# A feed-forward pass whose loops take eight groups a turn in place of four

**Profiler page.** One profiled execution on the slowest core, in us unless ns is written; L12 is line 12 of the kernel. 1 busy time (PEld: TensorE's weight loads), 2 busy tenths in 40 slices (PEclk: granted clock), 3 DMA queues, 4 the chain that ended last, 5 costly groups with the idle time before them and its releaser, 6 DMA issues. The chain is left out here.

```text
span 6294.9 us, 122405 instructions
## 1 busy us (share of the span) xinstructions
PE 5222.4 (83%) x24185; PEld 3430.6 (54%) x24185; DVE 5191.7 (82%) x22411; ACT 3432.4 (55%) x8453; POOL 3334.7 (53%) x3183
## 2 busy tenths in 40 slices
PE   4999979999996999999478888886999999999400
PEld 2555556666665888888356666663444444444200
DVE  5999957777775888888688888877999999999676
ACT  3666656666663333333199999993455544554200
POOL 1222277777772777777567777763444444444200
PEclk8999989999997888888688888898999999999755
DMA  6999966766663444444233333322222222222599
GB/s 208 357 363 359 366 187 215 214 207 208 207 210 105 144 144 142 142 143 145 78 83 89 89 89 88 88 71 88 95 95 98 97 95 95 98 97 95 218 402 392
DMA packets 781616, 1055.16 MB, mean 168 GB/s; under 512 B 230869, under 2 KB 387196, under 8 KB 781260
## 3 DMA queue, kind: packets, MB, share of 16 engines
q1 hardware_dynamic: 670956, 835.86, 39.5%
q0 software_dynamic: 82080, 164.62, 9.2%
q10 hardware_dynamic: 28224, 51.39, 2.1%
HBM read 494.48 MB, written 573.46 MB: 170 GB/s over the span
## 5 line engine op out<-in xcount | busy, mean ns | idle before, releaser
L1745 PE MATMUL f_pH<-f_hT,F1T 128*128 128x512 f32 x1568 | 706.4, 593 | 0.0
L1751 PE MATMUL f_pF<-f_GT,F2T 128*128 128x512 f32 x1568 | 705.4, 592 | 0.0
L1666 POOL TENSOR_TENSOR f_r<-f_vu,half 128x4 f32<-128x4 f32 x196 | 199.6, 1018 | 792.5 <-DVE f_vu L95 792.5
L507 ACT ACTIVATE g_signs<-g_pF,g_FB 128x392 f32<-128x392 f32 x784 | 454.0, 586 | 273.9 <-PE g_pF L469 269.9
L1778 ACT ACTIVATE f_GT<-f_pH,fb 128x512 f32<-128x512 f32 x784 | 538.8, 687 | 100.7 <-PE f_pH L1745 98.5
L225 POOL DMA_INDIRECT e_XX<-tab_x,e_IB x392 | 418.6, 1068 | 170.4 <-issue 130.5
L2293 POOL TENSOR_TENSOR rstd<-vpe,half 128x4 f32<-128x4 f32 x196 | 205.2, 1047 | 570.6 <-DVE vpe L95 570.6
L225 POOL DMA_INDIRECT g_XS<-tab_xx,g_IB x392 | 405.3, 1034 | 155.0 <-issue 121.9
L1270 POOL DMA_INDIRECT tab_z<-e_O,e_OB x392 | 406.8, 1038 | 149.5 <-issue 146.4
L849 POOL DMA_INDIRECT tab_x<-g_O,g_OB x392 | 405.1, 1034 | 144.7 <-issue 143.2
L225 POOL DMA_INDIRECT g_XD<-tab_xx,g_IB x392 | 411.6, 1050 | 124.0 <-issue 121.6
(11 more groups left out here) (476 smaller groups left out, 16109.0 us busy)
## 6 DMA issues: line engine op xcount, KB each, us to landing
tab_xx<-X SPq DMA_DIRECT2D x196, 512.0 KB, 4.7
tab_st<-g_ST SPq DMA_DIRECT2D x196, 272.0 KB, 3.1
X<-in_x SPq DMA_DIRECT2D x196, 256.0 KB, 4.6
tab_h<-H1N SPq DMA_DIRECT2D x196, 256.0 KB, 4.5
tab_x<-X SPq DMA_DIRECT2D x196, 256.0 KB, 4.7
tab_z<-g_zero SPq DMA_DIRECT2D x98, 512.0 KB
f_X<-tab_x SPq DMA_DIRECT2D x196, 256.0 KB, 2.7
f_Z<-tab_z SPq DMA_DIRECT2D x196, 256.0 KB, 2.9
```

Source lines behind the costliest of these rows:

```text
L507: act.activation(signs[:, i], pF[0:EP, 0:T], ACT.Sign, bias=FB[:, st.wslot, t, 2 + i:3 + i], scale=-1.0, accum_out=raw[:, st.slot, t, i:i ...
L1745: nc.tensor.matmul(pH[c][:, :], k.F1T[:, c], hT[:, st.slot % 2], start=True, stop=True).then_inc(up_done, 1)
L1751: last = nc.tensor.matmul(pF[:, :], k.F2T[:, c], GT[:, st.slot % 2, c], start=c == 0, stop=c == 3)
```

**Timings so far.**

| What | Number |
|---|---|
| time, median of three | 6293.73 us |
| profiled execution: its time; its span | 6296.68 us; 6294.9 us |
| the feed-forward pass, about | 4287 to 5898 us of the span |
| VectorE busy from 4800 to 5200 us | 378.10 of 400 us, 1713 instructions |
| TensorE busy in the same stretch, granted clock | 382.19 of 400 us, 1.00 |
| ScalarE, GpSimd busy in the same stretch | 200.78, 161.85 us |
| TensorE idle until VectorE's `f_HN` (L1718), 4400 to 5800 us | 62.4 us in 42 waits, longest 1.5 us |
| VectorE, tiles `g_MH` L536 loop, 1300 to 1500 us | 520 instructions |
| VectorE, tiles `g_MH` L994 loop, 2300 to 2500 us | 603 instructions |
| VectorE, input pass, 400 to 500 us | 447 instructions |
| instruction DMA packets (queues q14 and q8), 4400 to 5800 us | none |

**Task.**

```python
y = x + z
h2 = _layernorm(y, ln2_g, ln2_b)
ffn = jax.nn.gelu(h2 @ ffn_w1.T + ffn_b1, approximate=False) @ ffn_w2.T + ffn_b2
y2 = y + ffn
g = jnp.mean(y2, axis=0, keepdims=True)
s = jax.nn.sigmoid(jax.nn.relu(g @ se_w1.T + se_b1) @ se_w2.T + se_b2)
return y2 * s
```

**Patch.** In `ffn_pass` alone, the call of `run_steps` on each of the five engines gets `2 * SLOTS` (8) as `unroll` in place of the default `SLOTS` (4). The stages, their order, the buffers and the semaphores stay.

```diff
-            run_steps(sp, NG, [(0, load), (6, store)])
+            run_steps(sp, NG, [(0, load), (6, store)], 2 * SLOTS)
...
-            run_steps(pool, NG, [(1, rsqrt2), (0, rsqrt1), (6, add_rows)])
+            run_steps(pool, NG, [(1, rsqrt2), (0, rsqrt1), (6, add_rows)], 2 * SLOTS)
...
-            run_steps(v, NG, [(2, scale), (5, add_ffn), (1, centre), (0, take)])
+            run_steps(v, NG, [(2, scale), (5, add_ffn), (1, centre), (0, take)], 2 * SLOTS)
...
-            run_steps(pe, NG, [(4, down), (2, turn), (3, up), (4, turn_back)])
+            run_steps(pe, NG, [(4, down), (2, turn), (3, up), (4, turn_back)], 2 * SLOTS)
...
-            run_steps(act, NG, [(4, down_bias), (2, affine), (3, gelu)])
+            run_steps(act, NG, [(4, down_bias), (2, affine), (3, gelu)], 2 * SLOTS)
```

**Outcome.** New time over old: 1.0025, so close to no change.

The kernel takes 6310.57 us (median of 20 runs) against 6293.4 us for the kernel before (median of 20), 17.2 us more: ratio 1.0025, 95% interval 1.0019 to 1.0032. The profiled execution took 6307.16 us. In the profiled executions the feed-forward pass accounts for it: from the first `f_O` of VectorE to the last it was 5897.7 - 4313.8 = 1583.9 us, and it is 5908.1 - 4307.2 = 1600.9 us now, 17.0 us more.

A forecast was written before the change was run, and what follows sets the result against it. VectorE was taken to set the feed-forward pass's pace, with TensorE close behind. New turn ends minus old, 22 x 3.6 - 45 x 0.8 = 79 - 36 = +43 us, led to a forecast of 6335 us, range 6272 to 6366.

The forecast's parts named there:

- the doubled body would be fetched anew: VectorE's feed-forward loop: the body of eight, about 280 instructions, would be fetched anew each turn, unlike the body of four.
- nothing else would fill the stop: Feed-forward loop: TensorE has no work to fill VectorE's stop at a turn's end, since it lives on VectorE's tiles.
- The old end of a turn at 0.8 us: VectorE's feed-forward loop of four: each turn's end costs about 0.8 us, 45 x 0.8 = 36 us in all.
- The new end of a turn at 3.6 us: VectorE's feed-forward loop of eight: each turn's end costs 3.6 us, 22 ends making 79 us; +26 at 2.8, +70 at 4.8.
- the time might rather fall to 6275 us because the body still fits: Rival, feed-forward loop: nothing is fetched and halved turns save 18 us, giving 6275 us; chance of faster 0.15.

**Why the prediction was right in its mechanism and wrong in its size.**

**The main cause.** Unrolled to eight groups, VectorE's loop body no longer stays where it is fetched from: it is fetched anew each turn, and VectorE, which sets the pace of this pass, stands still for about 3 us at each jump back. The 22 new ends of a turn cost about 55 us where the 45 old ones had cost about 36, and the kernel took 6310.57 us in place of 6293.4, 17.2 us longer. With VectorE alone at eight the kernel took 6308.91 us against 6294.37 and showed 21 stops from 4400 to 5800 us, 62.3 us, and five instruction packets a turn; with the other four engines at eight and VectorE at four it took 6291.89 us, ratio 0.9994 (0.9985 to 1.0004), with no stop above 0.4 us and, from 4500 to 5700 us, no instruction packet. A body of four, padded with 48 small instructions a step to about the length of the body of eight, stopped every four steps, 31 times and 92.7 us in 1200 us, with the same five packets a turn; one padded with 20 a step ended its turns with 0.4 us, as before, and without a packet.

The Trainium skill says this in "Runtime: NRT & Kernel Launch", section "Instruction fetch mechanics": "Branching breaks sequential prefetch", and a taken branch whose target is no longer in the current window has to wait for a DMA of the target. The trace agrees: the stops stand at the jump back alone, one 8 KB instruction packet moves within the stop that ends at 4791.40 us, and inside a turn of eight or of sixteen groups VectorE has no idle time over 0.3 us, but for one wait of 0.4 us on TensorE. DMA by queue, 4789 to 4791.40 us, after the change:

```profile
q14 instruction: 1, 0.01, 0.8%
```

The packet's own transfer is short: 0.8% of 16 engines in 2.4 us is 0.3 us on one of them. What fills the rest of the stop no row shows.

**That the doubled body would be fetched anew: right.** It was read from other VectorE loops of this kernel with fewer listed instructions a turn (241 and 257 against 280), which stopped once a turn while instruction packets moved. That the body of eight is fetched anew carried over from them, and so did the order of the stop: 2.97 us here.

**That nothing else would fill the stop: right.** TensorE idles 3.28 us before the transposes that need the tile `f_HN`:

```profile
4792.64 1.11 PE L1738 MATMUL f_pT<-ident,f_HN 128*128 128x128 f32 x4 [3.28 <-DVE f_HN L1718]
```

**The old end of a turn at 0.8 us: right in its size, not in its parts.** A turn of four lasts 32.72 us; at the 63.81 / 8 = 7.98 us a group that the difference between the turns of sixteen (130.13 us) and of eight (66.32 us) gives, its end costs 32.72 - 4 x 7.98 = 0.8 us; at 7.94 us, the shortest step of the turn in question (4841.43 to 4849.37 us), it would be 1.0. The prediction made it up of 0.40 us of issue and the longer first instruction run, 2.06 us in place of 1.11. These two give 1.35 us, more than the end costs. Part of it comes back at once, in the four subtractions that begin `centre`, 0.86 us behind a turn's end and 1.50 in the next step; VectorE before the change:

```profile
4827.67 0.86 DVE L1701 TENSOR_SCALAR f_X<-f_X,f_mean 128x128 f32<-128x128 f32 x4
...
4835.08 1.50 DVE L1701 TENSOR_SCALAR f_X<-f_X,f_mean 128x128 f32<-128x128 f32 x4
```

**The new end of a turn at 3.6 us: wrong, and this is the step that failed.** The forecast set 22 new ends of a turn at 3.6 us against 45 old ones at 0.8, and took the 3.6 from the middle of the stops of the other loops, 2.8 and 4.8 us. Here the end of a turn costs 66.32 - 8 x 7.98 = 2.5 us. So the sum is 22 x 2.5 - 45 x 0.8 = 55 - 36 = +19 us, where the prediction had 79 - 36 = +43 (which makes 6336.7 us; it wrote 6335); 17.2 us were measured. The same comes out without the time of a group: a turn of eight lasts 66.32 us where two of four lasted 65.44, so 0.88 us more, or 19 us in 22 turns. A kernel slower by more than 0.3% had been given a chance of 0.70, one within 0.3% 0.15; at 0.27% the second came. Two things make the difference. The idle time itself is 62.4 / 21 = 2.97 us here, near the lower of the two loops that were looked at; with it the sum would be 65 - 36 = +29. And idle time is not yet lost time, a distinction that the prediction made for the old end of a turn and not for the new one: the step behind the stop lasts 7.42 us (4791.40 to 4798.82) in place of 7.93. What it saves stands in the first row instructions of `centre`, VectorE after the change:

```profile
4793.03 0.87 DVE L1701 TENSOR_SCALAR f_X<-f_X,f_mean 128x128 f32<-128x128 f32 x4
...
4808.38 1.49 DVE L1701 TENSOR_SCALAR f_X<-f_X,f_mean 128x128 f32<-128x128 f32 x4
```

Behind a stop the four take 0.87 us, in another step 1.49. In the other steps GpSimd adds to its running sum at that moment; in the stop it does so while VectorE stands (GpSimd, after the change):

```profile
4789.31 1.26 POOL L1676 TENSOR_TENSOR f_total<-f_total,f_O 128x512 f32<-128x512 f32 x1
...
4800.01 1.27 POOL L1676 TENSOR_TENSOR f_total<-f_total,f_O 128x512 f32<-128x512 f32 x1
```

The first of these ends at 4790.57 us, before VectorE starts again; the second ends at 4801.27 us, and so lies beside the first subtraction of its step, which starts at 4800.45 us and takes 0.91 us alone. At the old end of a turn the same addition falls on another instruction (GpSimd before the change):

```profile
4825.74 1.32 POOL L1676 TENSOR_TENSOR f_total<-f_total,f_O 128x512 f32<-128x512 f32 x1
```

It lies beside the run of VectorE that starts at 4825.09 us and takes 2.06 us in place of 1.11, and the subtractions behind it are quick. So the long instruction of VectorE is, each time, the one beside the addition. That the addition holds VectorE up is read from these rows only; no run took it away. The Trainium skill has it in "SBUF — State Buffer", section "SBUF: two separate sides": VectorE and GpSimd share a port pair, which a GpSimd instruction, or one of VectorE in a two-port mode or with two SBUF inputs (the latter only against a GpSimd instruction that reads SBUF), locks for its whole length, while the other engine blocks. The rows agree, and none of them shows the port or the mode.

**That the time might rather fall to 6275 us because the body still fits: did not happen,** but its size was sound: halving the ends of a turn at an unchanged cost of 0.8 us would have been worth 18 us.

The change is thus two effects that work against each other: 36 us of old turn ends removed, 55 us of longer ones put in. The sign hangs on whether two old ends cost less than one new one, 1.6 against 2.5 us. At sixteen groups four old ends, 3.2 us, stand against one new one of 2.6, and the kernel with VectorE alone at sixteen was faster: 6278.89 us, ratio 0.9974 (0.9962 to 0.9985).

**What to carry to other kernels.**

Before unrolling a loop further, look whether instruction packets move while it turns: none means that its body stays, and a longer one may lose that. Once a body is fetched anew the price is one stop for each jump back, 2.97 us with eight groups a turn and 3.03 with sixteen, so a body that is past that point is better unrolled much further than a little. Unroll the engine that sets the pace by itself: eight groups on the other four engines changed nothing.

**What the runs showed of the hardware.**

- A loop body that is fetched anew costs one stop at the jump back, with eight groups a turn 2.97 us of idle time and 2.5 us of time, with sixteen 3.03 and 2.6; of the five packets of 8 KB that move in the turn from 4791.40 to 4857.75 us, one moves within the stop and four while the engine works (with sixteen groups about eight move a turn). New inside a turn is a hitch of 0.2 us, once a turn, in the tiny instructions of the moments, 4.9 us in all, and with sixteen groups a second one of 0.2 us in the middle of the turn; that they come from the fetching is not shown.
- No length that was tried gave a part of a stop: with 20 small instructions more in each of four steps 0.4 us and no packet, with 48 more 3 us and five packets a turn.
- Small semaphore instructions are not free once they pile up: 20 a step behind VectorE's row instructions left a turn of four at 32.76 us, against 32.72; 48 a step lengthened each step by about 1 us, from 7.9 to 8.9 us, and the four `bn_stats` of a tile, with three behind each, took 1.26 us in place of 0.87.
- After the stop that ends at 4791.40 us TensorE's eight `up` matmuls took 4.86 us in place of 3.60, and the granted clock of VectorE's step was 0.77, in the next step 1.00: behind 3.28 us of idling TensorE ran for a part of the step at the lower of its two levels, 1.2 GHz in place of 2.4. Behind 2.50 us of idling at the next turn's end they took 3.60 us. The slower clock cost VectorE nothing there: in that turn TensorE had caught up, and was the one that waited at its end.
